# Order of scores, scales and feed-forward pieces in the last block of a state-space layer

### What is the reference?

```python
x = x + mixer(layernorm(x))        # 32 heads, state of 32, a scan over time
x = x + ffn(layernorm(x))

# mixer, one step of the scan (proj, conv, silu and the norms of B and C before it)
S = 1.0 / (1.0 + dt * k + dt * dt * A)
z = S * (z - dt * A * s + dt * (Bz * u))
s = s + dt * z + dt * (Bx * u)
y = Cz . z + Cx . s
out = ((y + skip * value) * silu(gate)) @ W_out.T

# feed-forward: m1, m2 are outer products of tokens 1 to 16
h = gelu(x @ W1.T + scale * (x @ m1.T) + b1)
out = h @ W2.T + scale * (h @ m2.T) + b2
```

### Which lines change?

`last_half` has another order of pieces on TensorE, ScalarE and VectorE. Scales and scores of the last operand stage come ahead of feed-forward pieces, and the first state outputs ahead of the second local ones. The feed-forward results of units 3 to 7 are taken out by VectorE from banks 2 and 3 of PSUM, in place of units 5 to 7 from bank 4. For units 3 to 6 the residual and the bias are added by VectorE; for the others by two products on TensorE, as before. The hidden rows of unit 7 lie in banks 0 and 1.

```diff
@@ -268,6 +268,8 @@
         h_ready = sem("h_ready")
         o_mm = sem("o_mm")
         o_step = sem("o_step")
+        o_last = sem("o_last")
+        x1b = sem("x1b")
         stored = sem("stored")
 
         REC = 2 * 2 * M
@@ -281,7 +283,7 @@
         LAST_USE = (7, 8, 3, 4)
 
         UA = NB - 2
-        UE = NB - 3
+        UE = NB - 5
 
         FREE = (None, None, 4, 7, 12, 14, EH + 4, EH + 7)
 
@@ -297,6 +299,16 @@
             w = tile[:, before[0], :, before[1], r] if len(tile.shape) == 5 else tile[:, before[0], before[1], r]
             dims = [list(d) for d in v.ap]
             return bass.AP(v.tensor, v.offset, [dims[0], [w.offset - v.offset, 2]] + dims[1:])
+
+
+        def turned(u):
+            return ps[:, 4, TB * u:TB * u + TB] if u < 2 else ps[:, 6, 0:TB]
+
+        def hidden_rows(u, hb):
+            return ps[:, (0 if u + 1 == NB else 6) + hb // 2, TB * (hb % 2):TB * (hb % 2) + TB]
+
+        def results(u):
+            return ps[:, 4 if u < UE else 2 + u % 2, 0:TB]
 
         block = ctx.enter_context(nc.Block())
         head = [(w_in, a["w_in"]), (ident, a["ident"]), (coef, a["sel"]), (a_ch, a["A_ch"]), (conv_b, a["conv_b"]), (skip, a["skip"])]
@@ -379,7 +391,10 @@
             residual_rows(NB - 1)
             yd = a["y"].rearrange("(i p) d -> p i d", p=P)
             for u in range(NB):
-                sp.wait_ge(o_step, u + 1)
+                if u < UE:
+                    sp.wait_ge(o_step, u + 1)
+                else:
+                    sp.wait_ge(o_last, u - UE + 1)
                 sp.dma_start(yd[:, 2 * u:2 * u + 2, :], x1[:, 2 * u:2 * u + 2, :]).then_inc(stored, 16)
             sp.wait_ge(stored, 16 * NB)
 
@@ -590,7 +605,7 @@
                 pe.wait_ge(root, 2 * b + 4 if not isinstance(b, int) or b + 1 < NB else 2 * NB)
                 pe.wait_ge(yg_step, 2 * b + 2)
                 if b + 1 == NB:
-                    pe.wait_ge(o_step, NB - 1)
+                    pe.wait_ge(o_step, UE)
                 for i in range(2):
                     for half in range(2):
                         mm = pe.matmul(ps[:, 4, DM * i:DM * i + DM], YG[:, half, P * i:P * i + P], w_out[:, half, :],
@@ -616,14 +631,14 @@
             def turn_tokens(u):
 
                 pe.wait_ge(x1_ready, NB if u + 1 < NB else NB + 1)
-                if u:
+                if u >= 2:
                     pe.wait_ge(h_ready, 4 * u - 2)
                 if u < UA:
                     pe.wait_ge(norm_act, 2 * u + 2)
                 else:
                     pe.wait_ge(norm_dve, 2 * (u - UA) + 2)
                 for i in range(2):
-                    mm = pe.transpose(ps[:, 6 if u else 4, DM * i:DM * i + DM], xn2[:, u % 3, i, :], ident[:, :])
+                    mm = pe.transpose(turned(u)[:, DM * i:DM * i + DM], xn2[:, u % 3, i, :], ident[:, :])
                 mm.then_inc(turned2, 1)
 
             def hidden(u):
@@ -632,26 +647,38 @@
                 if u == 0:
                     pe.wait_ge(ffn_ready, 2)
                 for hb in range(4):
-                    if u:
+                    if 0 < u < NB - 1:
                         pe.wait_ge(h_ready, 4 * u - 2 + 2 * (hb // 2))
-                    pe.matmul(ps[:, 6 + hb // 2, TB * (hb % 2):TB * (hb % 2) + TB], w1[:, P * hb:P * hb + P],
+                    pe.matmul(hidden_rows(u, hb), w1[:, P * hb:P * hb + P],
                               xn2T[:, TB * u:TB * u + TB], start=True, stop=True).then_inc(h_mm, 1)
 
-            def back(u):
+            def residual_added(u):
 
                 if u == 0:
                     pe.wait_ge(ffn_w, 80)
+                    pe.wait_ge(copied2, 2)
+                elif u < UE:
+                    pe.wait_ge(o_step, u)
                 else:
-                    pe.wait_ge(o_step, u)
-                out = ps[:, 4, 0:TB]
+                    pe.wait_ge(x1_ready, NB + 1)
+                    pe.wait_ge(o_last, u - UE - 1)
+                out = results(u)
                 pe.matmul(out, ident[:, :], x1_flat[:, TB * u:TB * u + TB], start=True, stop=False)
                 pe.matmul(out.rearrange("p (i d) -> p i d", d=DM), ident[:, :],
                           b2b.unsqueeze(1).broadcast_to([P, 2, DM]), start=False, stop=False)
+
+            def back(u):
+
+                alone = UE <= u < NB - 1
+                if alone and u < UE + 2:
+                    pe.wait_ge(ec, EC * NB)
+                elif alone:
+                    pe.wait_ge(o_last, u - UE - 1)
                 for hb in range(4):
                     pe.wait_ge(h_ready, 4 * u + hb + 1)
                     for i in range(2):
-                        mm = pe.matmul(out[:, DM * i:DM * i + DM], hT[:, u % 2, hb, P * i:P * i + P],
-                                       w2[:, hb, :], start=False, stop=(hb == 3 and i == 1))
+                        mm = pe.matmul(results(u)[:, DM * i:DM * i + DM], hT[:, u % 2, hb, P * i:P * i + P],
+                                       w2[:, hb, :], start=(alone and hb == 0 and i == 0), stop=(hb == 3 and i == 1))
                 mm.then_inc(o_mm, 1)
 
             def first_half(b, before):
@@ -732,48 +759,52 @@
                 outer_products()
                 scale(b, 2)
                 turn_tokens(0)
+                turn_tokens(1)
                 scale(b, 3)
                 hidden(0)
-                turn_tokens(1)
+                scale(b, 4)
+                residual_added(0)
                 back(0)
-                scale(b, 4)
+                chunk_inputs(b, 0)
                 hidden(1)
-                chunk_inputs(b, 0)
                 scale(b, 5)
                 inputs_moved(b, 0)
-                turn_tokens(2)
                 scores(b, 0, 0)
-                back(1)
                 scores(b, 0, 1)
                 scale(b, 6)
-                hidden(2)
-                turn_tokens(3)
-                back(2)
                 scale(b, 7)
                 scores(b, 0, 2)
+                scores(b, 0, 3)
+                residual_added(1)
+                back(1)
+                turn_tokens(2)
+                hidden(2)
+                residual_added(2)
+                back(2)
+                chunk_inputs(b, 1)
+                turn_tokens(3)
                 hidden(3)
-                scores(b, 0, 3)
+                inputs_moved(b, 1)
+                back(3)
+                scores(b, 1, 0)
                 turn_tokens(4)
-                back(3)
+                scores(b, 1, 1)
                 hidden(4)
+                outputs_local(b, (0,))
+                scores(b, 1, 2)
                 back(4)
-                chunk_inputs(b, 1)
                 turn_tokens(5)
-                inputs_moved(b, 1)
-                scores(b, 1, 0)
+                scores(b, 1, 3)
+                outputs_state(b, 0)
                 hidden(5)
-                scores(b, 1, 1)
+                outputs_local(b, (1,))
+                turn_tokens(6)
                 back(5)
-                turn_tokens(6)
-                scores(b, 1, 2)
-                outputs_local(b, (0,))
+                outputs_state(b, 4)
                 hidden(6)
-                scores(b, 1, 3)
+                projection(b)
                 back(6)
-                outputs_local(b, (1,))
-                outputs_state(b, 0)
-                outputs_state(b, 4)
-                projection(b)
+                residual_added(NB - 1)
                 turn_tokens(NB - 1)
                 hidden(NB - 1)
                 back(NB - 1)
@@ -985,9 +1016,9 @@
 
             def tokens_turned(u):
 
-                act.wait_ge(turned2, u + 1)
+                act.wait_ge(turned2, max(u + 1, 2))
                 act.wait_ge(rec_a, REC * NB)
-                act.activation(xn2T[:, TB * u:TB * u + TB], ps[:, 6 if u else 4, 0:TB], ACT.Copy).then_inc(copied2, 1)
+                act.activation(xn2T[:, TB * u:TB * u + TB], turned(u), ACT.Copy).then_inc(copied2, 1)
 
             def gelu(u):
 
@@ -995,13 +1026,13 @@
                     act.wait_ge(h_mm, 4 * u + 2 * (hb // 2) + 2)
                     if u >= 2:
                         act.wait_ge(o_mm, u - 1)
-                    act.activation(hT[:, u % 2, hb, :], ps[:, 6 + hb // 2, TB * (hb % 2):TB * (hb % 2) + TB], ACT.Gelu,
+                    act.activation(hT[:, u % 2, hb, :], hidden_rows(u, hb), ACT.Gelu,
                                    bias=b1[:, hb:hb + 1]).then_inc(h_ready, 1)
 
             def tokens_out(u):
 
                 act.wait_ge(o_mm, u + 1)
-                act.activation(x1_flat[:, TB * u:TB * u + TB], ps[:, 4, 0:TB], ACT.Copy).then_inc(o_step, 1)
+                act.activation(x1_flat[:, TB * u:TB * u + TB], results(u), ACT.Copy).then_inc(o_step, 1)
 
             def first_half(b, before):
                 rows_out(b, 1, 0, 2)
@@ -1049,35 +1080,31 @@
                 normed(0, 1)
                 normed(1)
                 tokens_turned(0)
+                tokens_turned(1)
                 split_scales(b, 1)
                 gelu(0)
```

(57 more changed lines are left out.)

### Where does the old version spend its time?

One profiled execution on the slowest core, in us unless ns is written; L12 is line 12 of the kernel. 1 busy time (PEld: TensorE's weight loads), 2 busy tenths in 40 slices (PEclk: granted clock), 3 DMA queues, 4 the chain that ended last, 5 costly groups with the idle time before them and its releaser, 6 DMA issues.

```text
span 910.1 us, 37561 instructions
## 1 busy us (share of the span) xinstructions
PE 700.7 (77%) x16912; PEld 539.2 (59%) x16912; DVE 801.2 (88%) x1574; ACT 481.2 (53%) x721; POOL 439.3 (48%) x578
## 2 busy tenths in 40 slices
PE   2267967977798769877798769885988789868875
PEld 2244655656566656656566557664665566647764
DVE  5667898999999999978999999999998999998411
ACT  2165665637474637455564648454835565364433
POOL 3000143594458456554459445745655545945350
PEclk9687997999899979899799989999998969968996
DMA  6022401211022102210122003210221011100000
GB/s 210 0 72 69 131 1 50 72 58 31 26 78 73 34 3 72 80 50 7 31 80 70 30 6 97 67 40 3 78 74 50 7 49 49 30 8 14 20 16 7
DMA packets 19152, 44.22 MB, mean 49 GB/s; under 512 B 3136, under 2 KB 9424, under 8 KB 18864
## 3 DMA queue, kind: packets, MB, share of 16 engines
q1 hardware_dynamic: 18992, 41.82, 14.2%
HBM read 39.13 MB, written 2.49 MB: 46 GB/s over the span
## 4 chain that ended last, share of the span: by engine, by line
DVE 47%; PE 31%; issue 9%; ACT 5%; POOL 3%; DMA 0%; DVEq 0%; POOLq 0%; ACTq 0%
PE ps L457 10%; DVE rec_t L1315 9%; DVE ZS L1319 9%; DVE ps L1357 6%; PE ps L554 5%; DVE AB L1357 5%; PE ps L473 3%; DVE E L1398 3%; POOL C L1147 3%; DVE raw L1357 2%; DVE rt L1334 2%; DVE AB L1284 2%; PE ps L637 2%; DVE AB L1276 2%; PE ps L653 2%
## 5 line engine op out<-in xcount | busy, mean ns | idle before, releaser
L457 PE MATMUL ps<-V,w_ring 128*128 128x256 f32 x1024 | 266.7, 409 | 34.9 <-ACT raw L892 18.9
L457 PEld LDWEIGHTS ps<-V,w_ring 128*128 128x128 f32 x1024 | 197.6, 202 | 79.7 <-issue 29.7
L1319 DVE TENSOR_TENSOR ZS<-ZS,rec_t 128x128 f32<-128x128 f32 x512 | 151.1, 333 | 0.0
L1315 DVE TENSOR_TENSOR rec_t<-AB,ZS 128x128 f32<-128x128 f32 x512 | 150.3, 332 | 0.3
L554 PE MATMUL ps<-C,raw 32*32 32x32 f32 x8192 | 95.4, 200 | 47.7 <-issue 34.1
L882 ACT ACTIVATE sq<-ps 128x512 f32<-128x512 f32 x128 | 76.5, 599 | 105.2 <-PE ps L457 104.4
L554 PEld LDWEIGHTS ps<-C,raw 32*32 32x32 f32 x8192 | 85.7, 112 | 70.2 <-issue 70.0
L1147 POOL TENSOR_TENSOR C<-AB,raw 128x1024 f32<-128x1024 f32 x32 | 75.6, 2389 | 80.1 <-DVE AB L1357 80.1
L1136 POOL TENSOR_TENSOR raw<-AB,E 128x1024 f32<-128x1024 f32 x16 | 38.1, 2380 | 106.7 <-DVE AB L1357 106.7
L1357 DVE TENSOR_TENSOR ps<-raw,ps 128x1024 f32<-128x1024 f32 x64 | 78.2, 1222 | 12.1 <-PE ps L493 11.3
L1184 POOL TENSOR_TENSOR st_all<-hist,kin 128x128 f32<-128x128 f32 x64 | 47.2, 738 | 75.2 <-ACT kin L941 70.8
(11 more groups left out here) (182 smaller groups left out, 1370.6 us busy)
## 6 DMA issues: line engine op xcount, KB each, us to landing
w_ring<-in_w_bc SPq DMA_DIRECT2D x64, 512.0 KB, 3.4
x_scratch<-raw SPq DMA_DIRECT2D x1, 1024.0 KB, 3.9
xt<-in_x SPq DMA_DIRECT2D x8, 128.0 KB, 2.2
out_y<-xn_pad SPq DMA_DIRECT2D x8, 128.0 KB, 3.5
x<-x_scratch SPq DMA_DIRECT2D x7, 128.0 KB, 3.5
coef<-in_sel SPq DMA_DIRECT2D x1, 512.0 KB, 5.5
w_conv<-in_conv_w SPq DMA_DIRECT2D x1, 512.0 KB, 4.6
w_ring<-in_w SPq DMA_DIRECT2D x2, 256.0 KB, 2.7
```

The lines of the kernel that those rows point to most:

```text
L457: mm = pe.matmul(ps[:, 6 + u % 2, TB * i:TB * i + TB], weights[:, half, P * g4:P * g4 + P], V[:, half, :], start=(half == 0), stop=(half = ...
L1315: dve.tensor_tensor(rec_t[:, gh], m, two_ways(ZS, *src, r), ALU.mult).then_inc(rec_m, 1)
L1319: dve.tensor_tensor(two_ways(ZS, *new, r), two_ways(ZS, *old, r), rec_t[:, gh], op).then_inc(rec_a, 1)
```

### How long did it take before?

| | before |
|---|---|
| median of 3 runs | 912.59 us (910.25 to 915.97) |
| profiled execution, its time | 911.87 us |
| profiled execution, span | 910.1 us |
| VectorE busy | 801.2 us (88%) |
| TensorE busy, matmuls | 700.7 us (77%) |
| ScalarE busy | 481.2 us (53%) |
| GpSimd busy | 439.3 us (48%) |

### Did it help?

About level: a run takes 0.41% less time than it did.

The changed kernel takes 909.03 us (median of 20 runs, 903.57 to 912.64) where the kernel before takes 912.7 us (20 runs, 906.99 to 918.9). The ratio is 0.9959, with a 95% interval of 0.994 to 0.9979: faster by 0.4%, about 3.7 us. The profiled execution took 911.14 us, with a span of 909.4 us. It was forecast at 898 us.

The account below looks back on a forecast made before the run. Bound: VectorE's last operand stage, held up by TensorE's in-order pieces, then GpSimd states, ScalarE spreading and the closing series. Terms 7 + 5 + 3 = 15 us off 912.59 gave 898 us, range 889 to 909.

Parts of the forecast that it names:

- 12 us that were forecast ahead of the gating of the outputs: Ahead of the gating: 7 us from VectorE's operand-stage waits and 5 us from earlier state spreading.
- Three waits of VectorE: Last operand stage: waits of 2.58, 4.45 and 1.47 us behind feed-forward pieces go; about 7 of 8.5 us reaches the end.
- that last order: Input move behind unit 3's hidden product, which waits for a copy ending VectorE's queue; could help put back all 8.5 us.
- State spreading starts soon after the states: ScalarE's second-half spreading: earlier first state outputs let it start soon after states or unit 5's GELU; 5 of 9.7 us.
- The clock behind the gating: Projection, hidden and back products: shorter TensorE pauses and work kept for the end avoid half clock, returning 3 us.
- The fall-back, 926 us: Delayed input move and spreading put back 8.5 us, feed-forward pieces behind projection add some 14; slower by over 1%: 0.10.

### Why was the prediction wrong?

The forecast was 898 us, 15 us less; measured were 909.0 us, 3.7 us less. The direction was right. Of the 12 us that were forecast ahead of the gating of the outputs, 0.9 us came. What the forecast lacked is a term: it took TensorE's pieces to run as fast as in the kernel before once their waits were gone.

**The main cause.** In the new order TensorE runs out of instructions. Pieces of small products, 256 instructions in 1.22 to 1.29 us, stand next to each other, while blocks of 256 instructions came 3.5 to 4.5 us apart. Pauses of TensorE without a semaphore grew from 5.0 to 10.8 us. What shows it: with half of the products of four score pieces left out and long products of about the same TensorE time in their place, the changed kernel took 900.83 us, 8.2 us less (2 to 14 by the intervals), while by the same edit the kernel before took 911.0 us, a gain of 0.8 us and at most 3.4. With those four pieces computed twice, some 5 us of work, the changed kernel took 927.19 us, 15.8 us more; with some 5 us of long products added it took 907.37 us, not more than without them.

**Three waits of VectorE, 8.5 us, of which 7 us reach the end.** Failed: 0.7 us came. The wait of 4.45 us for a scale went and that of 1.47 us fell to 0.87 us, but the first, 2.58 us for scores, came back as 2.77 us: 1.83 us of it was now a pause between two packets of instructions, in the middle of those scores. VectorE still ended its operands 5.0 us sooner, 46.7 us behind the start of its last operand stage for 51.6. But the chunk inputs, which were to land some 7 us sooner, landed 56.3 us behind it for 57.0 us before. TensorE makes them, and it was busy with the feed-forward products of units 1 and 2 from 851.0 to 860.7 us, so that it began the chunk inputs 4.4 us after VectorE's last operand; unit 3's hidden product stood ahead of the move that follows. The forecast had named that last order as a danger, and taken off 1.5 us for such pieces. How much of the 4.4 us belongs to the order, and how much to the pauses of 1.83 and 2.37 us in the scores ahead of these products, no run tells. That delay did not set the time yet: in the kernel with fewer score instructions the chunk inputs came 55.8 us behind the start, and the outputs were gated 7.8 us sooner.

**State spreading starts soon after the states, worth 5 us.** Failed. It stood 9.7 us behind the end of the states before and 9.8 us after. The first state outputs, for which it waits, were held by pauses of 2.69 and 1.89 us, and then the hidden product of unit 5 took 3.73 us (unit 6's took 1.92), with a granted clock of 0.74 in the 10 us in which it began, and its GELU stood ahead of the spreading. With the spreading and the second outputs put ahead of that GELU and unit 5's back product the kernel took 908.92 us, the same within its measurement; with fewer instructions in the scores, and the order left alone, the spreading followed the states by 2.2 us, and unit 5's hidden product took 1.99 us. So most of this loss belongs to the supply and to the clock that was lower around the pauses, not to the order.

**The clock behind the gating gives back 3 us.** 4.0 us came: from the gating to the end 16.83 us before and 12.83 us after. But the clock is only part of it, so that the match is in part luck. The last hidden product took 1.99 us for 3.78, 1.8 us less, with a granted clock of 0.92 for 0.50 in the 10 us from 890 to 900 us ahead of it, which now have unit 6's products in them and TensorE busy for 9.49 us (4.80 before). Another 1.7 us came because the last unit's residual and bias products, 0.85 us each behind its hidden product before, now run ahead of it, which the forecast did not name. The projection ran in 0.89 us for 2.06, but unit 6's hidden product stood ahead of it, and its result was read 2.8 us behind the gating for 2.9 before.

**The fall-back, 926 us.** It did not come: of its two parts, the first, that the gains ahead of the gating are lost, nearly did; but the feed-forward pieces moved behind the projection filled TensorE's pauses there and did not lengthen the series.

What stays open: how much of the loss is due to two score pieces in a row, how much to the pauses in the scores of the first half of the groups, and how much to the clock, which the added long products could raise by themselves. No run here parts these. In the 10 us in which no block came there was no pause; whether a block that came then would have spared a later one, no run tells.

### What carries over to other kernels?

Before small products are put in a row, count their instructions, not only their time: here 256 instructions needed 3.5 to 4.5 us to come and 1.25 us to run, so long products between such pieces cost nothing that could be measured (twelve of them, some 5 us). A wait of an engine that is taken away is worth its length only if the next thing on the engine that ends it can run at once; look for pauses marked issue in the rows before: here 5.0 us of them stood there, and a denser order made them 10.8. And work held back for the series at the end can pay by keeping TensorE at the higher clock: the last hidden product took 1.99 us for 3.78.

### What did the runs show of the hardware?

- TensorE's instructions came in packets of 16.4 KB (133 packets, 2.18 MB, about 254 instructions each), 3.5 to 4.5 us apart when it was using them up, and pauses of 1.75 to 2.69 us stood at multiples of about 256 instructions. Three of them ended 2.5 to 2.9 us behind the start of a packet's slice.
- Adding some 5 us of long products did not make the kernel longer (0.9921 for 0.9959), and adding about 5 us of small ones made it 15.8 us longer.
